# The middle of a two-layer spectral kernel rebuilt: kernels loaded per frequency, mixed products kept in DRAM, and the next image's coefficients loaded by ScalarE's queue

## The edit

Layer 0's weights come in four pieces through two buffers, and GpSimd and VectorE pack them by mode. The products, their placing and the quadratic sums go in six pieces of 24 modes that overlap. Layer 1 goes in 16 chunks, each of two frequencies of the rows (two 64-partition halves, 17 modes each; the first holds rows 0 and 16): kernels are turned 17 at a time, and the modes, not the kernels, are now the stationary operand, in four variants (GpSimd builds these from modes and their halves swapped by DMA), so that 18 products of up to 128 columns (34 for a chunk's 34 modes before, of up to 64) do a chunk. VectorE adds layer 0's part and each chunk's result goes to DRAM (`q_scratch`) by five DMAs. The inverse has no `bases` and no `turn_basis`: ScalarE's queue loads an image's coefficients from `q_scratch` with four DMAs when it begins the columns of the image before, and ScalarE copies them to `qs` (for the first image VectorE copies half).

```diff
...
-CHUNK = 16
-CHUNKS = MODES // CHUNK
-KG = CHUNK // 4
+CHUNKS = MR - 1
+ROWS = NR
+XW = NR * C
+VAR = 4
+TGROUPS = [range(a, min(a + 4, ROWS)) for a in range(0, ROWS, 4)]
+TBANKS_FIRST, TBANKS = (0, 1, 0, 1, 0), (0, 1, 2, 3, 7)
+ACT_GROUPS, DVE_GROUPS = (0, 1, 2), (3, 4)
+KK = 4
+Q_DMAS = 5
...
+            for i in range(W0_PIECES):
+                if i == 0:
+                    sp.wait_ge(turned, B * GROUPS)
+                    sp.wait_ge(cols_done, B * COLUMN_PIECES)
+                elif i >= 2:
+                    sp.wait_ge(packed_pool, 2 * (i - 1))
+                for rows, w in ((slice(0, C), w_dram[0]), (slice(C, P), w_dram[1])):
+                    sp.dma_start(w0_rawv[rows, i % 2], w[i]).then_inc(w0_loaded[i], 16)
+            def load_k(c):
+                for x, rows in zip(frequencies(c), (slice(0, HALF), slice(HALF, P))):
+                    for ri in range(2):
+                        sp.dma_start(rawv[rows, c % 2, ri].rearrange("p t j -> p (t j)"), k_dram[ri][x]
+                                     ).then_inc(k_loaded[c % 2], 16)
...
+                    else:
+                        a, e = 2 * j, MX - 2 * j - 1
+                        src = xm[of, :].rearrange("p (x w) -> p x w", w=NR * B)
+                        sp.dma_start(xswv[to, j % 2, 0], src[:, a:a + 2].rearrange("p x w -> p (x w)")
+                                     ).then_inc(swapped[j % 2], 16)
+                        sp.dma_start(xswv[to, j % 2, 1], src[:, e:e + 2].rearrange("p x w -> p (x w)")
+                                     ).then_inc(swapped[j % 2], 16)
+            def write_q(c):
+                sp.wait_ge(q_out, c + 1)
+                for m, k, tile in (((0, 0, 0), (MR - 1, 1, 1)) if c == 0 else ((c, q_buffer(c)[0], q_buffer(c)[0]),)):
+                    for i in range(4):
+                        src = qov[k][32 * i:32 * i + 32, 0:KK * 2 * C].rearrange("p (kk n o) -> p kk n o", kk=KK, n=2)
+                        dst = q_write[:, i:NR - 1:4, m]
+                        sp.dma_start(dst, src[:, :, i % 2]
+                                     ).then_inc(q_written[k], 16)
+                    sp.dma_start(q_write[:, NR - 1, m], qov[k][tile * HALF:tile * HALF + VAR * B, KK * 2 * C:]
+                                 ).then_inc(q_written[k], 16)
...
+            for c in range(CHUNKS):
+                if c + 2 < CHUNKS:
+                    if c < 2:
+                        sp.wait_ge(regrouped_pool, c + 1)
+                    else:
+                        sp.wait_ge(regrouped_act, c - 1)
+                        sp.wait_ge(regrouped_dve, c - 1)
+                    load_k(c + 2)
+                if c % 2 and c + 3 < CHUNKS:
+                    sp.wait_ge(s_built, c + 1)
+                    swap((c + 3) // 2)
+                if c:
+                    write_q(c - 1)
+            write_q(CHUNKS - 1)
...
+            def y0_chunk(t):
+                pe.wait_ge(x0_stored, (YC * (t + 1) - 1) // 48 + 1)
+                if t >= 2:
+                    pe.wait_ge(y0_stored, t - 1)
+                for f in reversed(range(YC)):
+                    a = max(0, f - WIDE + 1)
+                    last = nc.tensor.matmul(banks[0:C, 4 + t % 2, a * 2 * B:(f + 1) * 2 * B], w0v[:, t * YC + f],
+                                            xs0f[:, t * YC + a:t * YC + f + 1], start=True, stop=True)
...
-            def prepare(k, i, reused):
-                pe.wait_ge(regrouped_act, k + 1)
-                pe.wait_ge(regrouped_dve, k + 1)
-                if reused:
-                    pe.wait_ge(kt_act, k - 1)
-                    pe.wait_ge(kt_dve, k - 1)
-                for e in range(2):
-                    for g in range(KG):
-                        last = nc.tensor.transpose(banks[:, 2 * i + e, g * P:(g + 1) * P], raw2v[:, i, g, e, :],
-                pe.wait_ge(staged, k + 1)
-                if reused:
-                    pe.wait_ge(turned_stored, k - 1)
-                nc.tensor.matmul(banks[:, 4 + i, 0:CHUNK * B], const("minus_j"), xstv[:, i, :, 0, :],
-                                 start=True, stop=True).then_inc(turned_done, 1)
-            def mix(k, i, reused):
-                pe.wait_ge(kt_act, k + 1)
-                pe.wait_ge(kt_dve, k + 1)
-                pe.wait_ge(turned_stored, k + 1)
-                if reused:
-                    pe.wait_ge(summed, k - 1)
-                for f in reversed(range(CHUNK)):
-                    a = max(0, f - WIDE + 1)
-                    last = nc.tensor.matmul(banks[0:C, 6 + i, a * 2 * B:(f + 1) * 2 * B], ktv[:, i, f],
-                                            xstv[:, i, a:f + 1], start=True, stop=True)
...
+            def turn_kernels(c):
+                if c < 2:
+                    pe.wait_ge(regrouped_pool, c + 1)
+                else:
+                    pe.wait_ge(regrouped_act, c - 1)
+                    pe.wait_ge(regrouped_dve, c - 1)
+                for g, ts in enumerate(TGROUPS):
+                    bank = (TBANKS_FIRST if c == 0 else TBANKS)[g]
+                    if c == 0 and g >= 2:
+                        pe.wait_ge(kt_act, g - 1)
+                    elif c == 1:
+                        if g == 0:
+                            pe.wait_ge(kt_dve, len(DVE_GROUPS))
+                        elif g == 2:
+                            pe.wait_ge(dve_mix, AFTER["var1"])
+                        elif g == 3:
+                            pe.wait_ge(y0t_stored, YCHUNKS)
+                    elif c and g in ACT_GROUPS:
+                        pe.wait_ge(kt_act, (c - 1) * len(ACT_GROUPS) + g + 1)
+                    elif c:
+                        pe.wait_ge(kt_dve, (c - 1) * len(DVE_GROUPS) + g - len(ACT_GROUPS) + 1)
+                    for i, t in enumerate(ts):
+                        last = nc.tensor.transpose(banks[:, bank, i * P:(i + 1) * P], raw2v[:, t].rearrange("p ri j -> p (ri j)"),
+            def mix(c):
+                pe.wait_ge(kt_act, (c + 1) * len(ACT_GROUPS))
+                pe.wait_ge(kt_dve, (c + 1) * len(DVE_GROUPS))
+                pe.wait_ge(s_built, c + 1)
+                if c:
+                    pe.wait_ge(q_out, max(1, c - 1))
+                def product(x, tile, n, modes, bank, at, start, stop):
+                    return nc.tensor.matmul(banks[tile * HALF:tile * HALF + modes * VAR * B, bank, at:at + modes * C],
+                                            sscol[:, c % 2, x, n * VAR * B:(n + modes) * VAR * B],
+                                            ktv[c % 2][:, x, n * C:(n + modes) * C], start=start, stop=stop)
+                k = q_buffer(c)[0]
+                for kk in range(KK):
+                    for x in range(2):
+                        for tile in range(2):
+                            product(x, tile, 4 * kk + 2 * tile, 2, 4 + (k if c else x), kk * 2 * C,
+                                    x == 0 or c == 0, x == 1 or c == 0)
+                for x in range(2):
+                    last = product(x, k if c else x, NR - 1, 1, 6, 0, x == 0 or c == 0, x == 1 or c == 0)
...
+            for c in range(CHUNKS):
+                mix(c)
+                if c + 2 < CHUNKS:
+                    turn_kernels(c + 2)
...
+            def store_kernels(c):
+                for g in ACT_GROUPS:
+                    ts = TGROUPS[g]
+                    act.wait_ge(kt_done, c * len(TGROUPS) + g + 1)
+                    if c >= 2:
+                        act.wait_ge(mixed, c - 1)
+                    nc.scalar.copy(ktt[c % 2][:, :, :, ts[0]:ts[-1] + 1],
+                                   banks[:, (TBANKS_FIRST if c == 0 else TBANKS)[g], 0:len(ts) * P
+                                         ].rearrange("p (t x q) -> p x q t", x=2, q=HALF)).then_inc(kt_act, 1)
+            def regroup(c):
+                act.wait_ge(k_loaded[c % 2], (c // 2 + 1) * 64)
+                act.wait_ge(kt_done, c * len(TGROUPS))
+                nc.scalar.copy(raw2v[:, :, 0], rawv[:, c % 2, 0]).then_inc(regrouped_act, 1)
...
+            for c in range(1, CHUNKS):
+                store_kernels(c)
+                if c + 1 < CHUNKS:
+                    regroup(c + 1)
+            def load_q(b):
+                for q in range(2):
+                    for r in range(2):
+                        act.dma_start(q0[q * NR:(q + 1) * NR, r * MR * C:(r + 1) * MR * C],
+                                      q_read[2 * q + r, bass.ds(b, 1)].rearrange("b n mo -> (b n) mo")
+                                      ).then_inc(q_loaded, 16)
+            def store_q(k, j):
+                if j == 0:
+                    act.wait_ge(q_loaded, k * 64 + 64)
+                nc.scalar.copy(qsv[0:2 * NR, j * QG:(j + 1) * QG, :],
+                               q0v[0:2 * NR, :, j * QG:(j + 1) * QG].rearrange("nb k o -> nb o k")).then_inc(q_stored, 1)
...
+                if more:
+                    if isinstance(k, int) and k == 0:
+                        act.wait_ge(first_q_stored, QGROUPS // 2)
```

(242 more changed lines are left out.)

331 lines of the change are left out of this document (116 added, 215 removed).

## The computation

```
# layer 0: 12 x 12 modes, one 64x64 matrix for each mode
x_ft = fft2(_gn(x))[:, :, :12, :12]
x = x + real(ifft2(pad(einsum('bcmn,comn->bomn', x_ft, w_real + 1j * w_imag))))
# layer 1: 32 x 17 modes, kernel[x, y] is 64x64; rows 0..15 and the last 16 of the half-spectrum
Xf = rfftn(_gn(x), norm='forward')
Yf[:, :16, :17] = einsum('xyij,bxyj->bxyi', kernel[:16, :17], Xf[:, :16, :17])
Yf[:, -16:, :17] = einsum('xyij,bxyj->bxyi', kernel[-16:, :17], Xf[:, -16:, :17])
out = x + irfftn(Yf, norm='forward')
# _gn: mean and variance over 2 channels and all pixels; x (8,256,256,64) f32,
# w (64,64,12,12) x2, kernel (32,17,64,64) x2
```

## Where the time went without the edit

| what | us |
|---|---|
| time, median of 3 runs (1193.3 to 1195.38) | 1194.47 |
| time of the profiled execution | 1197.16 |
| its span | 1195.3 |
| forward part, to the issue of layer 0's weights | 0 to 358.3 |
| wait for the weights, statistics of layer 0 | 358.3 to 384.8 |
| layer 0's products | 384.8 to 416.9 |
| statistics of layer 1 and first preparations | 416.9 to 440.0 |
| 34 chunks of layer 1 | 440.0 to 547.8 |
| coefficients of the first image, built and turned | 547.8 to 556.8 |
| first columns | 556.8 to 571.3 |
| inverse from the first rows on | 571.3 to 1195.3 |

### Its profile

How to read it: one execution, slowest core, us unless ns; L and a number is a source line. 1 busy time by engine, 2 the same in 40 slices (tenths; PEclk the granted TensorE clock), 3 DMA queues, 4 the chain that set the end, 5 groups by cost and what they waited for, 6 DMA issues and landing times.

```text
span 1195.3 us, 23710 instructions
## 1 busy us (share of the span) xinstructions
PE 997.6 (83%) x9050; PEld 581.2 (49%) x9050; DVE 736.6 (62%) x1289; ACT 294.5 (25%) x592; POOL 9.5 (1%) x6
## 2 busy tenths in 40 slices
PE   5799999999995969998999987788778777887770
PEld 1144444443353959998555544444444444444340
DVE  2988989899893054452777765465555644654460
ACT  1244434344352024442121211112111011111000
POOL 0000000000000010000000000000000000000000
PEclk9999999999996969997898988878879768778875
DMA  9999999999947035550599999999999999999997
GB/s 383 403 383 403 383 376 418 386 396 416 381 205 158 3 104 162 167 163 1 207 401 424 423 427 427 426 427 424 423 418 377 427 405 399 427 409 403 424 411 320
DMA packets 89669, 410.07 MB, mean 343 GB/s; under 512 B 7200, under 2 KB 42144, under 8 KB 42400
## 3 DMA queue, kind: packets, MB, share of 16 engines
q1 hardware_dynamic: 89632, 409.54, 85.6%
HBM read 275.29 MB, written 134.22 MB: 343 GB/s over the span
## 4 chain that ended last, share of the span: by engine, by line
DMA 52%; PE 24%; DVE 14%; SPq 5%; issue 2%; ACT 0%; DVEq 0%
DMA out<-ring 34%; DMA ring<-in_x 16%; DVE arena L808 11%; PE banks L539 6%; PE banks L598 4%; SPq L295 3%; PE banks L522 3%; PE banks L493 3%; PE banks L584 2%; PE banks L370 2%; DMA arena<-in_L_conv_w_imag 2%; SPq L337 2%; DVE ring L994 1%; PE banks L386 1%; PE banks L528 1%
## 5 line engine op out<-in xcount | busy, mean ns | idle before, releaser
L994 DVE TENSOR_TENSOR ring<-ring,banks 128x512 f32<-128x512 f32 x512 | 321.6, 683 | 261.3 <-DMA ring<-in_x 147.0
L598 PE MATMUL banks<-z,back 64*128 64x512 f32 x1024 | 354.7, 750 | 104.4 <-DVE ring L994 93.3
L808 DVE BATCH_NORM_STATS2 arena<-ring 128x6 f32<-128x512 f32 x512 | 305.3, 679 | 45.5 <-DMA ring<-in_x 45.5
L370 PE MATMUL banks<-ring,early 128*34 128x512 f32 x1024 | 243.6, 603 | 28.5 <-DMA ring<-in_x 28.4
L598 PEld LDWEIGHTS banks<-z,back 64*128 64x128 f32 x1024 | 139.9, 220 | 185.7 <-DVE ring L994 135.6
L584 PEld LDWEIGHTS banks<-back,qs 64*34 64x34 f32 x4096 | 133.2, 118 | 109.1 <-issue 108.2
L766 ACT COPY z<-banks 128x512 f32<-128x512 f32 x128 | 75.0, 586 | 435.6 <-PE banks L584 435.6
L584 PE MATMUL banks<-back,qs 64*34 64x64 f32 x4096 | 153.3, 231 | 0.6 <-ACT qs L758 0.6
L370 PEld LDWEIGHTS banks<-ring,early 128*34 128x34 f32 x1024 | 64.7, 112 | 152.4 <-issue 106.3
L641 ACT COPY arena<-banks 98x512 f32<-98x512 f32 x128 | 73.7, 589 | 149.6 <-PE banks L370 149.6
L539 PE MATMUL banks<-arena 128*64 128x64 f32 (+3 forms) x1088 | 70.1, 223 | 0.0
(11 more groups left out here) (92 smaller groups left out, 369.2 us busy)
## 6 DMA issues: line engine op xcount, KB each, us to landing
ring<-in_x SPq DMA_DIRECT2D x240, 1024.0 KB, 15.3
out<-ring SPq DMA_DIRECT2D x128, 1024.0 KB, 20.6
arena<-in_L_conv_kernel_re SPq DMA_DIRECT2D x34, 256.0 KB, 2.9
arena<-in_L_conv_kernel_im SPq DMA_DIRECT2D x34, 256.0 KB, 3.2
arena<-in_L_conv_w_real SPq DMA_DIRECT2D x1, 2304.0 KB, 15.5
arena<-in_L_conv_w_imag SPq DMA_DIRECT2D x1, 2304.0 KB, 25.9
early<-in_early_c SPq DMA_DIRECT2D x1, 710.0 KB, 11.8
back<-in_back_c SPq DMA_DIRECT2D x1, 256.0 KB, 24.5
```

The lines of the kernel that those rows point to most:

```text
L370: last = nc.tensor.matmul(banks[half * HALF:half * HALF + HB, t % 4], row_basis[:, ht], xs[:, t // 2, ht, half, (t % 2) * WT:(t % 2 + 1) * ...
L598: nc.tensor.matmul(banks[:, 4 + t % 4, :], inverse_basis("rows", half, ht * P, P), zv[half * HALF:half * HALF + KROWS, j % 2, w_at:w_at + ...
L808: last = nc.vector.bn_stats(bnv[:, hf, g, :], xpos[:, hf, g])
L994: v.tensor_tensor(dst, dst, banks[:, 4 + t % 4, :].rearrange("p (w c) -> p w c", c=C), ALU.add).then_inc(added, 1)
```

## Timing with the edit

The edit cost 6.2% of the run time.

The changed kernel takes 1268.82 us (median of 4 runs, 1268.4 to 1269.3) where the kernel before took 1194.82 beside it: a ratio of 1.0622, with a 95% interval of 1.0603 to 1.064. It is slower by 74 us. The profiled execution took 1268.61 us, its span is 1266.4 us against 1195.3.

What follows compares the result with a forecast made beforehand. DMA was taken to hold the inverse, so the middle's savings move the end: first chunk's start -8, chunks -20, behind the last chunk +2, loads +5, sum -21 us; with overlaps rarely whole, 1178 us, range 1150 to 1212.

Steps and rivals of the forecast that it cites:

- seven loads of 0.3 MB: In the DMA-held inverse: the added coefficient loads cost about 5 us in all, priced at 416 GB/s.
- two DMA trips and copies: Behind the last chunk: these take about 11 us where building and turning took 9, a term of +2 us.
- the inverse is held by DMA: From the first rows on: DMA at 416 GB/s, share 1.01, sets the time, so savings in the middle move the end.
- work taken from VectorE and TensorE: In each image of the inverse: the work these two engines lose saves nothing.
- A chunk's 17 turns: In each new layer 1 chunk: turning the kernels takes 2.2 us, where eight turns took 1.02.
- The first chunk's products: End of layer 0's part: they begin at about 432 us instead of 440, a term of -8 us.
- the 7 us more: Layer 0's weights: waits for packing and a last pack move the products' start from 384.8 to 392 us.
- products and statistics: Layer 0, six overlapping pieces: 30 us and a tail of 10, where they took 32 and then 23.
- Sixteen chunks: Layer 1 in the middle: 5.5 us a chunk, 88 us instead of 108, a term of -20 us.
- The ring of regrouping, turning and storing: In each chunk: this limits, with 1.2 us, 2.2 of turns, about 1.2 of stores and hand-overs, 5.5 in all.
- SyncE's queue as a danger: In the chunk loop: some 13 issues set the pace; at 9 us a chunk, near 1225 us; slower had chance 0.18.
- the other danger named: In the chunk loop: GpSimd sets the pace; at 9 us a chunk, near 1225 us; slower had chance 0.18.

## Looking back

### Why the prediction was wrong: seven loads of 0.3 MB cost 77 us, not 5

**The main cause.** The forecast was 1178 us, and 1268.8 were measured. The kernel became slower because the coefficients of an image are loaded by DMAs of 17 rows, and such a DMA moves its rows one after another, at the rate of one DMA engine. With no other traffic the four of them took 12.3 us for 0.29 MB, a steady 27 GB/s, one sixteenth of the 427 GB/s that 16 engines reach in the inverse of the kernel before. Inside the inverse, where DMA is what the time hangs on, one engine then has 0.296 MB / 27 GB/s = 11.0 us of extra work per image, by estimate, and the 1 MB transfers of the ring beside it end late: a store beside a load took 33 us where none took over 27 before. Seven such loads are 77 us, and the inverse from the first rows on grew from 624.0 to 701.1 us. That the two agree so closely is in part chance: the third to the seventh image grew by 12.5 us each (81.4 to 93.9 in the mean), the second by 18, the first and the last hardly or not at all. The rows show the loss in the mean: the DMA share fell from 1.01 to 0.91 and the rate from 416 to 356 GB/s, while VectorE waited 271 us for images where it had waited 147.

Cutting each load into one DMA of 16 rows and one of 1, and nothing else, brought the changed kernel to 1197.3 us, and the inverse to 634.9. Adding the 17-row loads to the kernel before, and nothing else, made it 1266.3 us; the same bytes as 16 rows and 1 made it 1204.9, so it is the shape and not the bytes or the second queue. Letting no work of an image wait for the loads' data left the changed kernel at 1268.2, so it is not ScalarE's wait either.

The trace does not name the engine of a packet. That it is one engine at a time rests on the rate, on the queue's share of 5.7%, and on the packets, of which no two of the 17-row loads ran together and up to 15 did once the rows were cut into 16 and 1. That it is the same engine in every image is likely from the sums, but not shown. The Trainium skill states the rule, in "DMA: Bandwidth & Descriptors", section "Why a DMA increments its semaphore by 16 and not by 1": a DMA issued from SyncE's or ScalarE's queue is spread over the largest number of engines, up to 16, that divides the slowest dimension (of those longer than 1) of both its access patterns, and it takes the lowest-numbered ones. By that rule 17 rows, a prime number, get one engine, and 16 rows get all; this case's runs agree, with 27 GB/s for the one and 1266 against 1205 us for the two shapes. That the lowest-numbered is meant, no run here shows.

**The step that failed.** The prediction priced the loads by their bytes at the rate of the whole stage: "the seven loads of coefficients there, some 0.3 MB each, add about 5 us at that rate". They cost 77.1. A term in a stage held by DMA has to be priced on the engine that gets it: at 27 GB/s that is 11.0 us per image and not 0.7. The same step was wrong a second time behind the last chunk, where two DMA trips and copies were put at 11 us and 22.3 were measured, with 12.3 in the load alone; with the load cut into 16 rows and 1 the whole gap was 13.4.

**What was right.** That the inverse is held by DMA, and that work taken from VectorE and TensorE there saves nothing: with the 17-row loads cut, the changed inverse, which has neither building nor turning of coefficients, took 634.9 us, as long as the inverse of the kernel before with the same bytes added. A chunk's 17 turns were put at 2.2 us and took 2.07 at full clock, its products at 2.2 and took 2.27 to 2.31. Where TensorE had stood for 8.8 and 3.9 us before them, the turns took 3.86 us, at a granted clock of 0.50 (1.2 GHz).

**What was right by luck.** The first chunk's products were forecast at 432 us and began at 431.6. But the forward part, which the change leaves alone, had ended 4.3 us earlier in that execution. Counted from its last column products, the stretch shrank from 81.3 to 77.1 us, by 4.2 and not by the 8 of the forecast: the weights did cost the 7 us more that were forecast (7.5), but products and statistics took 43.6 us where 40 were expected.

**What was half right.** Sixteen chunks were to take 88 us and took 96.9, 6.1 us each. The ring of regrouping, turning and storing was not what limited alone. The waits of the changed kernel between 355 and 660 us (us in total, times, longest us) name the loads:

```profile
ACT arena L855 <- DMA arena<-in_L_conv_kernel_im: 35.9, 12, 9.3
PE banks L636 <- ACT arena L855: 28.7, 9, 8.8
```

TensorE waited 28.7 us for ScalarE's regrouped kernels, and ScalarE waited 35.9 us for the kernels to land. SyncE's queue issues them one by one behind the stores to the scratch and the swaps, at 0.4 to 0.6 us each; the last chunk's load then took another 6.13 us to land. How much of this is issue and how much transfer was read from the trace and not tried by an experiment. The prediction had named SyncE's queue as a danger, with 13 issues a chunk (the trace has about 11), at 9 us a chunk and 1225 us in all; the queue was felt, at 6.1, but it is not why the kernel is slower. In all, the middle was to save 26 us, and even with the loads cut into 16 rows and 1 it saved 10.4 between the last column products and the first rows (212.6 to 202.2).

**GpSimd** was the other danger named. Each of its 64 operations that build the chunks' variants took 0.77 us, and the four of a chunk make 3.1 us, half of the chunk's 6.1; it waited 51.3 us for TensorE's products and didn't set the pace.

**What stays open.** Even spread over the engines the loads cost the inverse 10.9 us, 1.6 per image, and the kernel before 12 us, where their bytes at 416 GB/s would be 5. The single rows may be part of it: each is one packet of 0.17 us, and if the four of an image go to an engine that also has its share of the 16 rows, that engine has eight packets, 1.3 us per image. This is an estimate from the packets' times. Nothing was run to tell whether the single rows, the packets of the second queue or the moment of the loads is behind it. Nor is it clear why the kernel with its loads cut is 0.4% slower than the kernel before (1197.3 against 1192.9 us): in the two profiled executions the 10.4 us that its middle saves and the 10.9 that its inverse costs cancel, and these took 1197.1 and 1197.2 us.

### What to carry to other kernels

Before a DMA is added to a stage that DMA holds, look at how many of its engines it will use and not only at its bytes: four loads of 17 rows of 4 KB cost some fifteen times what their bytes are worth (11.0 us per image against 0.7), and the large transfers beside them waited. Here 16 rows and 1, in two DMAs instead of one, took back nearly all of it; no other row count was run. And when a stage's mean DMA share falls below 1.0 while no other engine is busier, look for one transfer whose rate is a small part of the whole, here a sixteenth, and whose packets never overlap.

### What the runs showed of the hardware that was not expected

DMAs of 17 rows of 4,352 bytes ran at 27 GB/s with nothing beside them, one row at a time; the same bytes in DMAs of 16 rows and of 1 had up to 15 rows under way at once. The packets of an image's load took 12.1 us in the one shape and 2.9 in the other. Work that runs one packet at a time slows a stream that fills all 16 engines by its full length and a little more: 11.6 us of packets per image cost 12.5 us in the images of the middle, and 75 to 77 us in all. Small added traffic in a full stream costs more than its bytes, 1.6 us for 0.3 MB.
